# A graph layer on one core: centring moved to the inputs, more alternations of two passes, another order at the end

### Which function is being tuned?

```python
# x: 5120 x 64, adj: 5120 x 5120, all float32; 2048 users, 3072 items
u = par_u[0] * par_u[1] * (diag_u[:, None] * x[:2048] @ W_u) + x[:2048]
i = par_i[0] * par_i[1] * (diag_i[:, None] * x[2048:] @ W_i) + x[2048:]
e = jnp.concatenate([u, i], axis=0)
h = adj @ (adj.T @ e)
mu, var = jnp.mean(h, axis=-1, keepdims=True), jnp.var(h, axis=-1, keepdims=True)
g = (h - mu) * jax.lax.rsqrt(var + 1e-5) * ln_gamma + ln_beta + x
x = layernorm(x + g)          # over the 64 features, without gain and bias
```

### What does the change do?

The weights and x each get their row means taken off, so that e comes out centred; before, e was centred after it was made. The two passes alternate in runs of four slots instead of eight. The y of the third block is copied by ScalarE and VectorE together, as that of the first two was. At the end the order is: second chunk of the last but one block (first half), first chunk of the last block, the rest of the last but one block, second chunk of the last block; both second chunks gather in the same PSUM banks. The last chunk's sums are added in two batches, with four spare matmuls ahead of the last two tail batches, and VectorE instead of GpSimd adds x in the first two tail batches.

```diff
+    LATE = [(PREV, 8, 12), (LAST, 0, 8), (PREV, 12, 16), (LAST, 8, 16)]
...
@@ gpsimd: centring @@
-                pool.wait_ge(e_summed, k + 1)
+                pool.wait_ge(x_meant, k + 1)
                 e_k = by_panel(e_all[:, k * BATCH * D:(k + 1) * BATCH * D])
-                nc.gpsimd.tensor_tensor(e_k, e_k, on_rows(e_sum[k % 2]), ALU.add).then_inc(e_ready, 1)
+                nc.gpsimd.tensor_tensor(e_k, by_panel(x_batch(k)), on_rows(x_sum[k % 2]), ALU.add).then_inc(x_centred, 1)
...
@@ vector: start @@
+            mean_x(0)
+            dve.wait_ge(w_in, 32)
+            for h in range(2):
+                at = slice(h * D, (h + 1) * D)
+                nc.vector.tensor_reduce(w_mean[at, :], w_block(h), AXIS.X, ALU.add).then_inc(w_summed, 1)
+            dve.wait_ge(w_summed, 2)
+            nc.vector.tensor_scalar(w_mean, w_mean, -1.0 / D, None, ALU.mult).then_inc(w_meant, 1)
+            dve.wait_ge(w_meant, 1)
+            for h in range(2):
+                mean = w_mean[h * D:(h + 1) * D, :].rearrange("p (g d) -> p g d", d=1).to_broadcast([D, 2, D])
+                nc.vector.tensor_tensor(w_block(h), w_block(h), mean, ALU.add).then_inc(w_ready, 1)
...
-            for k in range(NBATCH):
+            def add_e(k):
                 dve.wait_ge(xw_ready, k + 1)
+                if k >= 2:
+                    dve.wait_ge(e_ready, k - 1)
                 nc.vector.tensor_tensor(by_panel(e_tmp[k % 2]), by_panel(xw_ps[k % 2][:, :]),
                                         on_rows(row_scale[:, k * BATCH:(k + 1) * BATCH]), ALU.mult).then_inc(e_scaled, 1)
                 dve.wait_ge(e_scaled, k + 1)
-                dve.wait_ge(x_in[k], 16)
+                dve.wait_ge(x_centred, k + 1)
                 e_k = e_all[:, k * BATCH * D:(k + 1) * BATCH * D]
-                nc.vector.tensor_tensor(e_k, e_tmp[k % 2], x_batch(k), ALU.add).then_inc(e_added, 1)
-                dve.wait_ge(e_added, k + 1)
-                if k >= 2:
-                    dve.wait_ge(e_ready, k - 1)
-                nc.vector.tensor_reduce(e_sum[k % 2], by_panel(e_k), AXIS.X, ALU.add).then_inc(e_reduced, 1)
-                dve.wait_ge(e_reduced, k + 1)
-                nc.vector.tensor_scalar(e_sum[k % 2], e_sum[k % 2], -1.0 / D, None, ALU.mult).then_inc(e_summed, 1)
+                nc.vector.tensor_tensor(e_k, e_tmp[k % 2], e_k, ALU.add).then_inc(e_ready, 1)
+            mean_x(1)
+            add_e(0)
+            add_e(1)
+            mean_x(2)
+            mean_x(3)
+            add_e(2)
+            mean_x(4)
+            add_e(3)
+            add_e(4)
...
@@ vector: y of the third block; the tail constants go behind a slot of the second block @@
-                if b < 2:
+                if b < 3:
                     dve.wait_ge(y_turned, b + 1)
...
+                    if (b, k) == (1, 3):
+                        make_tail()
...
@@ vector: tail @@
             scale_g(0)
+            add_c(0)
             invert(1)
             scale_g(1)
-            dve.wait_ge(t_used, FIRST[NB])
-            dve.wait_ge(h_added, 8 * LAST - 8)
-            for g in range(4):
-                last = nc.vector.tensor_tensor(sums_of(1, g), sums_in(LAST, 1, g), sums_of(1, g), ALU.add)
-            last.then_inc(h_last, 1)
+            add_c(1)
             reduce_z(0)
             invert_z(0)
             reduce_z(1)
+            invert_z(1)
+            dve.wait_ge(t_used, FIRST[NB])
+            dve.wait_ge(h_added, moved(PREV - 1, 1) + 4)
+            for k in range(2, 4):
+                t, n = NORM[k]
+                at = slice((t - PA) // 2, (t - PA + n) // 2)
+                for g in range(4):
+                    to = sums_of(1, g)[:, at]
+                    last = nc.vector.tensor_tensor(to, sums_in(LAST, 1, g)[:, at], to, ALU.add)
+                last.then_inc(h_last, 1)
...
@@ tensor: order of the passes @@
-            for b in range(2, NB):
-                chunk(b, 0)
-                if b + 1 < NB:
-                    behind(b + 1, *range(2 if b == 2 else 5, 10))
-                chunk(b, 1)
-                if b + 2 < NB:
-                    behind(b + 2, 0, 1, 2, 3, 4)
+            for b in range(3, LAST):
+                product(b, 0, 4)
+                behind(b + 1, 5, 6)
+                product(b, 4, 8)
+                behind(b + 1, 7, 8, 9)
+                if b < PREV:
+                    product(b, 8, 12)
+                    behind(b + 2, 0, 1)
+                    product(b, 12, 16)
+                    behind(b + 2, 2, 3, 4)
+            product(PREV, 8, 12)
+            product(LAST, 0, 8)
+            product(PREV, 12, 16)
+            product(LAST, 8, 10)
+            turn_h(0)
+            sum_squares(0)
+            product(LAST, 10, 11)
+            turn_h(1)
+            sum_squares(1)
+            product(LAST, 11, 16)
+            pe.wait_ge(sd_ready, 2)
+            for i in range(4):
+                mm = pe.matmul(spare_ps, e_all[:, 0:P], e_all[:, P:2 * P], start=True, stop=True)
+            mm.then_inc(warmed, 1)
```

More of the change, by code:

```diff
@@ L213, in landed, with number @@
                 engine.wait_ge(a_in[HALF[b]][s], 16 * ((b - 1) // 2 + 1))
-        def slot(n):
-            if n >= FREE:
-                at = HALF[PREV] * NT * W + (n - FREE) % RSLOTS * SLOT
+        def number(b, k):
+            if b < PREV or k < SA[PREV] and b == PREV:
+                return FIRST[b] + k
+            n = FREE
+            for of, k0, k1 in LATE:
+                if of == b and k0 <= k < k1:
+                    return n + k - k0
+                n += k1 - k0
+        def slot(n):
+            late = n - FREE
+            if 0 <= late < 8 or 12 <= late < 16:
+                at = HALF[PREV] * NT * W + late % 12 * SLOT
+                return ring[:, at:at + SLOT]
+            if late >= 16:
+                at = HALF[LAST] * NT * W + (late - 16) * SLOT
                 return ring[:, at:at + SLOT]
@@ L232, in sums_of, with moved @@
             return h_sums[:, 4 * PW * chunk:4 * PW * (chunk + 1)].rearrange("p (t g i) -> p g t i", g=4, i=Q)[:, g]
+        def moved(b, chunk):
+            return 8 * (b - 1) + 4 * chunk if b < LAST else 8 * (PREV - 1) + 4
         def sums_in(b, chunk, g):
@@ L241, in by_panel, with w_block, load_w @@
             return ap.rearrange("p (t d) -> p t d", d=D)
+        def w_block(h):
+            return w2[h * D:(h + 1) * D, :].rearrange("p (g c) -> p g c", g=2)[:, :, h * D:(h + 1) * D]
+        def load_w(engine, h):
+            engine.dma_start(w_block(h), weights.rearrange("(g d) c -> d g c", g=2)).then_inc(w_in, 16)
         def on_rows(ap):
@@ L306, in add_sums @@
                 for g in range(4):
-                    n = 8 * (b - 1) + 4 * chunk + g
+                    n = moved(b, chunk) + g
                     pool.wait_ge(h_moved, n + 1)
-                    if n >= 8:
-                        pool.wait_ge(h_added, n - 7)
+                    if b >= 2:
+                        pool.wait_ge(h_added, moved(b - 1, chunk) + g + 1)
                     to = sums_of(chunk, g)
@@ L344, in _ @@
             act.dma_start(const_sb, constants).then_inc(const_in, 16)
-            for h in range(2):
-                act.dma_start(w2[h * D:(h + 1) * D, :].rearrange("p (g c) -> p g c", g=2)[:, :, h * D:(h + 1) * D],
-                              weights.rearrange("(g d) c -> d g c", g=2)).then_inc(w_in, 16)
+            load_w(act, 0)
             act.dma_start(vec_row, vectors).then_inc(vec_in, 16)
@@ L366, in copy_y @@
                     act.wait_ge(t_used, FIRST[b - 1])
-                for c in range(2):
-                    for dh in range(1 if b < 2 else 2):
+                for c in halves or range(2):
+                    for dh in range(1 if b < 3 else 2):
                         for g in range(4):
@@ L374, in move_sums @@
             def move_sums(b, chunk):
-                act.wait_ge(t_used, FIRST[b] + SA[b] * (chunk + 1))
+                act.wait_ge(t_used, number(b, SA[b] * (chunk + 1) - 1) + 1)
                 for g in range(4):
@@ L390, in _ @@
             copy_y(1)
-            for b in range(1, NB):
+            move_sums(1, 0)
+            copy_y(2, 0)
+            move_sums(1, 1)
+            copy_y(2, 1)
+            for b in range(2, NB):
                 move_sums(b, 0)
-                if b + 1 < NB:
+                if b < LAST:
                     copy_y(b + 1)
+                if b < PREV:
                     move_sums(b, 1)
@@ L505, in turn_y, with make_tail @@
                         last.then_inc(y_ready_v, 1)
[L508 to L514, removed]
+            def make_tail():
+                dve.wait_ge(tail_made, 2)
+                dve.wait_ge(gamma_ready, 1)
+                for h in range(2):
+                    at = slice(h * D, (h + 1) * D)
+                    nc.vector.tensor_scalar(gc2[at, at], fold_sb[at, :], gamma_col[at, :], None, ALU.mult)
+                    last = nc.vector.memset(ones2[at, h:h + 1], 1.0)
```

(75 more changed lines are left out.)

109 lines of the change are left out of this document (55 added, 54 removed).

### Where does the old version spend its time?

How to read it: one execution, slowest core, us unless ns; L and a number is a source line. 1 busy time by engine, 2 the same in 40 slices (tenths; PEclk the granted TensorE clock), 3 DMA queues, 4 the chain that set the end, 5 groups by cost and what they waited for, 6 DMA issues and landing times.

```text
span 412.5 us, 15127 instructions
## 1 busy us (share of the span) xinstructions
PE 389.0 (94%) x7046; PEld 260.3 (63%) x7046; DVE 265.5 (64%) x258; ACT 107.8 (26%) x267; POOL 92.3 (22%) x105
## 2 busy tenths in 40 slices
PE   7969999979999999999999999999999999999981
PEld 6856766555666656665666666556566656666771
DVE  2996750591376484948558493946749483999555
ACT  2112220701340161143016113401611340153232
POOL 0310030203058303204030411403041130303232
PEclk9998999998999999999999999999999999999975
DMA  8999999999267959795886979598697969000003
GB/s 251 348 349 362 385 386 386 386 384 387 104 224 289 310 207 378 246 388 195 327 305 214 377 244 387 174 349 287 229 331 252 390 227 336 2 4 5 2 27 102
DMA packets 61300, 108.63 MB, mean 263 GB/s; under 512 B 2219, under 2 KB 15148, under 8 KB 61238
## 3 DMA queue, kind: packets, MB, share of 16 engines
q1 hardware_dynamic: 60784, 107.49, 73.2%
q10 hardware_dynamic: 454, 0.19, 0.2%
HBM read 106.35 MB, written 1.31 MB: 261 GB/s over the span
## 4 chain that ended last, share of the span: by engine, by line
PE 82%; DVE 10%; issue 2%; ACT 2%; DMA 1%; POOL 0%; ACTq 0%; DVEq 0%
PE psum L638 40%; PE psum L677 39%; DVE turned L489 5%; ACT y_rep L371 2%; PE psum L691 2%; PE psum L699 1%; DMA ring<-in_weights_dram 1%; DVE e_all L467 1%; DVE stat L471 1%; DVE ring L462 1%; DVE stat L520 0%; DVE h_sums L574 0%; POOL h_sums L313 0%; DVE x_all L563 0%; DVE y_rep L554 0%
## 5 line engine op out<-in xcount | busy, mean ns | idle before, releaser
L489 DVE STREAM_TRANSPOSE turned<-ring 128x1280 f32<-128x1280 f32 x136 | 192.6, 1477 | 63.2 <-PE psum L677 63.1
L638 PE MATMUL psum<-ring,e_all 128*64 128x256 f32 (+1 forms) x1760 | 180.0, 363 | 1.4 <-POOL e_all L288 0.6
L677 PE MATMUL psum<-turned,y_rep 32*64 32x320 f32 x4352 | 160.3, 434 | 8.1 <-issue 4.7
L638 PEld LDWEIGHTS psum<-ring,e_all 128*64 128x64 f32 x1760 | 120.6, 138 | 61.7 <-issue 12.5
L677 PEld LDWEIGHTS psum<-turned,y_rep 32*64 32x64 f32 x4352 | 99.3, 133 | 65.2 <-issue 16.8
L313 POOL TENSOR_TENSOR h_sums<-h_new,h_sums 128x320 f32<-128x320 f32 x76 | 63.6, 870 | 280.6 <-ACT h_new L384 280.6
L371 ACT COPY y_rep<-y_own 32x256 f32<-32x256 f32 (+1 forms) x160 | 62.7, 392 | 94.8 <-DVE y_own L499 92.9
L384 ACT COPY h_new<-psum 128x320 f32<-128x320 f32 x76 | 30.5, 428 | 166.8 <-PE psum L677 146.7
L499 DVE STREAM_TRANSPOSE y_own<-psum 128x256 f32<-128x256 f32 (+1 forms) x11 | 4.6, 418 | 61.3 <-PE psum L638 61.3
L489 DVE STREAM_TRANSPOSE ring<-ring 128x1280 f32<-128x1280 f32 x24 | 33.7, 1473 | 0.3
L677 PE MATMUL psum<-ring,y_rep 32*64 32x320 f32 x768 | 26.6, 429 | 0.0
(11 more groups left out here) (52 smaller groups left out, 77.4 us busy)
## 6 DMA issues: line engine op xcount, KB each, us to landing
ring<-in_adj_dram SPq DMA_DIRECT2D x90, 1024.0 KB, 11.3
ring<-in_adj_dram SPq DMA_DIRECT2D x20, 512.0 KB, 9.2
x_all<-in_x_dram SPq DMA_DIRECT2D x5, 256.0 KB, 6.1
out_dram<-x_all SPq DMA_DIRECT2D x2, 384.0 KB, 2.5
out_dram<-x_all SPq DMA_DIRECT2D x2, 256.0 KB, 2.4
ring<-in_constants_dram ACTq DMA_DIRECT2D x1, 96.0 KB, 3.2
ring<-in_weights_dram ACTq DMA_DIRECT2D x2, 32.0 KB, 4.4
ring<-in_diags_dram ACTq DMA_DIRECT2D x1, 20.0 KB
```

The source lines that it names most:

```text
L489: nc.vector.transpose(slot(n).rearrange("p (m t i) -> p t m i", i=Q, m=GA), of.rearrange("p t (m j) -> p t m j", j=Q)).then_inc(t_ready, 1)
L638: mm = pe.matmul(y_ps(b)[D * c:D * (c + 1), 0:cols], e_all[:, t * D:(t + 1) * D], panels(b)[:, t, cols * c:cols * (c + 1)], start=(t == 0) ...
L677: mm = pe.matmul(h_ps(b, chunk)[g][D * h:D * (h + 1), 0:PW], y_rep[b % 2][rows, m * D:(m + 1) * D], by_half[rows, i, h], start=(m == 0), s ...
```

### How long did it take before?

| | before |
|---|---|
| median time | 411.73 us |
| profiled execution: its own time / its span | 414.31 us / 412.5 us |
| mean granted TensorE clock | 0.973 |
| TensorE matmul busy | 389.0 us (94%) |
| VectorE busy | 265.5 us (64%) |
| ScalarE busy | 107.8 us (26%) |
| GpSimd busy | 92.3 us (22%) |
| first pass, L638, 1760 matmuls | 180.0 us busy |
| second pass, L677, 5120 matmuls | 186.9 us busy |
| turning of the slots, VectorE L489, 160 times | 226.3 us busy, mean 1,477 and 1,473 ns |
| adjacency loads | 104.9 MB, mean rate of all DMA 263 GB/s |

### Faster or slower?

Faster: a run takes 3.1% less time than it did.

| | before | after |
|---|---|---|
| median of the executions | 412.36 us (411.66 to 416.04, four) | 400.40 us (400.09 to 400.64, four) |
| ratio | | 0.9692, 95% interval 0.9633 to 0.9751 |
| profiled execution / its span | 414.31 / 412.5 us | 400.64 / 398.8 us |
| mean granted clock | 0.973 | 0.992 |
| TensorE matmul busy | 389.0 us | 385.8 us |

The kernel became some 3% faster, by 11 to 12 us. The profiled execution of before was 1.5 to 2.6 us slower than its medians here (411.7 to 412.8 us), so the spans, which differ by 13.7 us, overstate the change.

The account below looks back on a forecast made before the run. TensorE, 94% busy from about 14 us to 394 us, was taken to set the end. Savings of 2.5, 3.5, 3 and 2.5 us sum to 11.5 us of 411.7, less 1.5 us for overlaps: 402 us, range 397 to 408.

Parts of the forecast that it names:

- The likeliest case, faster: Whole kernel: it becomes faster, chance 0.86, with 402 us predicted.
- the four terms: Savings forecast: 2.5 us at the start, 3.5 us in the third block, 3 us in later blocks, 2.5 us in the tail.
- Third block: Third block, second pass: runs of four end starvation for turned slots; the 1.9 us wait and 1.8 us of clock go, 3.5 us.
- Later blocks: Blocks behind the third: shorter runs end VectorE's lag, worth about 1 us, for 0.6 us of switches per block; 3 us over eight.
- dear switches: Alternation of the passes: each switch costs 0.5 us instead of 0.15 us; part of the 416 us slower case, chance 0.04.
- Start: Before the first products: batch sums leave VectorE's chain, GpSimd's add leaves the path, tail constants move back; net 2.5 us earlier.
- Tail: Kernel's end: adding by batch shortens the wait by 0.7 us, spare matmuls fill the rest, full clock holds; together 2.5 us.
- The strongest rival: Last block's y copies come after only four products, with a new wait and clock dip, besides dear switches: 416 us; slower 0.04.

### Why was the prediction right?

I forecast 402 us (397 to 408) and measured 400.4 us. The likeliest case, faster, came out with the right size. But two of the four terms rest in whole or in part on a cause that the traces refute, and that the sum came out so close is partly luck.

**The main cause** is that TensorE, which is busy 94% of the time and sets the end, is fed with fewer gaps. Three parts of the change carry the gain. With the passes put back to runs of eight alone the kernel took 404.9 us (4.5 us more than 400.4). With e centred after it is made it took 404.1 us (3.7 us more). With the whole tail in its old order on all engines it took 403.9 us (3.5 us more). These add up to 11.7 us, against 11 to 12 us of gain. The sum is not quite exact: with the first two undone together with only the small part of the third (the add in one piece and no spare matmuls, 0.4 us) it took 407.3 us, 1.7 us less than single runs add up to. So part of them overlaps, and some of the gain may be left to parts that no run took back alone (the third block's y by two engines, the order of the last two blocks, TensorE's order at the start).

**Third block: the step that failed.** I put the 1.9 us gap at 90 us, and the clock dip behind it, down to starvation by the run of eight (1.48 us to turn a slot against 1.09 us of product on TensorE), and took 3.5 us for its removal. The gap lay inside the last slot of the run, six matmuls before its end, and VectorE had finished that slot 2.0 us before the gap began. A slot that takes 1.48 us is not yet starvation: in a run of eight with four slots ready at its start, the eighth was turned 0.46 us ahead of its product. With the runs of eight put back that stretch lost only 0.8 us, with no gap over 0.25 us. With the runs of four alone, put into the kernel before, the stretch took 3.5 us less in its trace, but the whole kernel gained 4.2 us by its median, of which the six blocks behind the third explain 3.5 us. So of the 3.5 us that I took, less than 1 us shows in the medians; the profiled execution of before, about 2 us over its median, held at least part of the rest.

**Later blocks: right size, mostly wrong reason.** I said that a run of eight lets VectorE fall behind, and that twice the switches would cost less than that lag: 3 us net. (My run of "ten loads" is one of five; its 80 matmuls and 8.8 us are right.) The block time went from 36.46 us on average to a steady 35.84 us, 3.3 us over six blocks. Against undisturbed chunks of 8.8 us, the twelve chunks of eight in these blocks lost 7.9 us before. Only 1.9 us of it fell in four chunks of 9.25 us, where TensorE waited for slots because VectorE took a row mean of 0.8 us between two of them. The greater part, 5.8 us, fell in five chunks of 9.8 to 10.2 us with pauses of 0.3 to 0.8 us, whose slots VectorE had finished 1.3 to 1.8 us earlier. These pauses stand at the same five places of the program in three more kernels with runs of eight, and each ends 1.2 to 1.6 us after a 16 KB packet of TensorE's instructions has landed (table below). So TensorE most likely waited for its own instructions there. All seven pieces of the 4.7 us that I read as waits of the second pass are of this kind, and none of the kernels with runs of four has one. A run of the second pass takes 512 matmuls and weight loads in 8.8 us, one of the first pass 160, so a shorter run gives the loading of instructions time to catch up; that is argued, since no run varied it alone. The rival, dear switches, was wrong: a run costs 0.16 to 0.19 us beyond its matmuls (3.61 us for 32 and 8.78 us for 80 of the first pass; 4.49 and 8.79 us for four and eight slots of the second), about 0.7 us a block for the four more switches. The runs of four alone, put into the kernel before, gained 4.2 us.

**Start: right mechanism, too small.** I took 2.5 us for VectorE's shorter chain; with the centring put back the kernel took 3.7 us more. I had the chain, but not that the last hop over GpSimd also kept TensorE from its first block (a wait of 1.6 us for GpSimd's e), nor that the clock would fall behind it (0.50 from 13.0 to 16.4 us). The dip at the first block's product, which I let stay, was gone in the trace of after (1.00 at 32 us for 0.50).

**Tail: right size, partly wrong reason.** I took 2.5 us for an earlier add and for spare matmuls that hold the clock. The old tail costs 3.5 us, but the two that I named are worth nothing much: without the spare matmuls the kernel took 400.4 us, the same, and with the add in one piece besides, 400.8 us, in its trace at full clock behind a wait of 1.94 us. One of the four executions of that last kernel took 403.6 us at a lower mean clock (0.979 for 0.990), so the two may still buy some steadiness. The rest, 3.1 us, came when the first two tail batches went back to two slots before the end, with the old order of VectorE, GpSimd and ScalarE. In that run's trace the clock was 0.50 for 3.4 us behind the batches' sums of squares, which cost 1.3 us; and the last scaling on VectorE took 1.62 us beside one on GpSimd, where it takes 0.95 us after the change. In the trace of before the clock fell behind its 1.84 us wait, and the last two batches took 7.9 us for 4.6 us after. That the fall comes from light work near the wait fits all these, but no run varied that work alone, so it is not shown.

**The strongest rival**, a new wait for the last block's y with a clock dip (416 us), did not come: no wait for y_rep but the first stands in TensorE's waits.

### What carries over to other kernels?

Where one engine alternates between two kinds of work, shorter runs can pay: four slots and runs of four made nearly every block take 35.84 us, at 0.16 to 0.19 us a switch. Here they removed two things at once, waits for a buffer and pauses of TensorE that had nothing to do with buffers.

Before you give a gap to a missing buffer, set the moment when the buffer was filled beside the moment when the gap began; here, in all seven pauses, it had been full for 1.3 us or more. A gap that stands at the same matmul in several kernels belongs to the program, so look at the instruction packets of the DMA queues as well. And ask whether other executions can have it: the profiled execution's own time against the median tells.

An engine's order in a tail belongs to the order of the others: with the early batches late again but VectorE's queue as it was, one change of place cost 6.6 us (some 1 us of it perhaps the chip's).

### What did the runs show of the hardware?

**TensorE can pause for its instructions.** The page of the kernel before counts the packets that bring instructions; queue q8 is taken for TensorE's, since its 55 packets of 16 KB stand beside some 14,200 matmuls and weight loads:

```profile
q8 instruction: 55, 0.90, 0.9%
```

Pauses of the second pass in the kernel before, for which the profile names no wait (all in us; "slot turned since" says for how long VectorE had finished the slot in which TensorE goes on, when the pause began):

| pause | length | slot turned since | last q8 packet landed | TensorE goes on |
|---|---|---|---|---|
| 85.63 | 0.30 | 6.7 | 84.57 | 85.93 |
| 90.60 | 1.90 | 2.0 | 90.96 | 92.49 |
| 132.52 | 0.32 | 1.8 | 131.31 | 132.84 |
| 187.31 | 0.38 | 1.5 | 186.22 | 187.69 |
| 242.39 | 0.40 | 1.5 | 241.27 | 242.79 |
| 277.58 | 0.76 | 1.3 | 277.00 | 278.34 |
| 332.33 | 0.66 | 1.8 | 331.71 | 332.98 |

The three kernels made from the one after, with runs of eight put back, have 16 more such pauses of 0.15 to 0.98 us, and they too end 1.2 to 1.6 us after a packet has landed. The last five places of the table come back in each of them, to within one matmul. All of these lie 120 matmuls or more into a run, while the adjacency is being loaded. In the last two blocks of before, where the DMA share is 0.02, 672 matmuls follow each other without one. No kernel with runs of four has such a pause of over 0.1 us in its second pass; in its first pass the kernel after has one, of 0.65 us, which ends 1.4 us after a packet. That TensorE waits for the packet is read from this agreement; no run changed the loading of instructions by itself.

**The granted clock does not follow from the length of one wait.** It stayed at 1.00 behind waits of 1.3, 1.41, 1.94 and, in two kernels, 3.12 us, and fell to 0.50 behind waits of 1.6, 1.84, 1.87 and 2.9 us, behind one of 3.12 us in a kernel with the same start (the first product took 6.26 us there for 4.57), and without a wait behind 2.4 us of matmuls of two columns (the old tail). It also differs between executions of one kernel: the kernel before had mean clocks of 0.960 to 0.985 with 416.6 to 409.0 us, the kernel after 0.990 to 0.993 within 0.6 us. The Trainium skill ("TensorE: Matmul & The Clock Gate", Part 1: The HAM clock gate) says that the point at which the clock changes varies from run to run, since its monitor does not start with the kernel; the wait of 3.12 us, borne at full clock in two traces and not in a third, agrees, but does not prove it. So part of what the change bought is steadiness, and one trace cannot tell what a given wait costs.
